# Mode products moved to the end of a layer, their evictions shared, and a scan that reads turned tiles

## The edit

First program: `mix()` leaves the start of a layer; `mix_next()` computes the next layer's mode products at the end of the present one, ahead of TensorE's jump. Half of the ten tiles go to `ga` tiles, which ScalarE evicts; matmuls of the fifth mode group are laid between those of the pairs. Two of the five tiles of the first `turn_d` of a layer go to ScalarE as well. In layer 0 the second half of `project_coords` of the next group moves behind `forward_w`. Second program: B and du are turned once a block so that tokens lie on partitions; ScalarE scales the turned du by a column of B (eight operations of 128x128 a state), TensorE turns the product back into PSUM (eight transposes of 128x128), and the scan reads it there. VectorE's product L1355 and the spread of B's row are gone; `hs` becomes two buffers.

```diff
 # TensorE, first program
-                def mix():
+                def mix_next():
...
+                    for p in range(2):
+                        pairs = [(ev_tile(), ga_tile()) for _ in range(2)]
+                        third = ev_tile() if p else ga_tile()
+                        passed()
+                        for a, pair in enumerate(pairs):
+                            k0 = MIX_K * a
+                            for k in range(MIX_K):
+                                for jj, ps in enumerate(pair):
...
+                                    if k == MIX_K - 1:
+                                        last.then_inc(ga_ready if jj else ev_ready, 1)
...
+                                if k % 2:
+                                    done = a == 1 and k == MIX_K - 1
+                                    fifth(third, MIX_K * p, (MIX_K * a + k) // 2,
+                                          (ev_ready if p else ga_ready) if done else None)
                 def turn_d(g):
                     for i in range(TURN_D):
-                        ps = ev_tile()
+                        shared = g == 0 and i % 2
+                        ps = ga_tile() if shared else ev_tile()
...
                 if kind != "first":
-                    mix()
-                    pe.wait_ge(ev_taken, ev0 + MIX_T + 1)
+                    pe.wait_ge(ev_taken, ev0 + MIX_V + 1)
+                    pe.wait_ge(ga_taken, ga0 + MIX_S + 1)
+                    passed()
                     v_at = inverse_h(turn_d(0))
...
+                    if ahead:
+                        project_coords(g + 1, range(NB // 4))
                     y_at = forward_w(g)
+                    if ahead:
+                        project_coords(g + 1, range(NB // 4, NB // 2))
...
                     forward_h(y_at)
+                mix_next()
 # ScalarE, first program
                 if kind != "first":
+                    for kg, k0 in [(1, 0), (1, MIX_K), (KG - 1, 0), (3, 0), (3, MIX_K)]:
...
+                        act.activation(s[:, 1, :, :, 1], z[:, :, :, 0], ACT.Copy, scale=-1.0)
+                        act.activation(s[:, 1, :, :, 0], z[:, :, :, 1], ACT.Copy)
+                        act.activation(s[:, 0], z, ACT.Copy).then_inc(ga_taken, 1)
 # TensorE, second program
+                for j, (c, n) in enumerate(rows):
+                    last = pe.matmul(psB[0:n, DS * j:DS * j + DS], u[:, c:c + n], xproj[:, DTR:DTR + DS],
+                                     start=True, stop=True)
...
+                for j, (c, n) in enumerate(rows):
+                    last = pe.transpose(psA[0:n, P * j:P * j + P], du[:, c:c + n], ident[:, :])
...
-                            wait(hc_ready if (i - 3) % 2 else b_used, (i - 3) // 2 + 1)
+                            wait(hc_ready if (i - 3) % 2 else scanned, (i - 3) // 2 + 1)
+                        if which == 0:
+                            wait(b_scaled, DS * s + n + 1)
+                            stand_alone(pe)
+                            for j, (c, m) in enumerate(rows[:len(rows) // scans(w)]):
+                                last = pe.transpose(slots[i % 3][:, m * j:m * j + m], b_du[n % 2][0:m, j, :],
+                                                    ident[0:m, 0:m])
+                            last.then_inc(S_(bc_ready), 1)
+                            return
 # ScalarE, second program
+                    for j, at in enumerate(blocks):
+                        ins = act.activation(b_du[i % 2][0:tp, j, :], du_t[0:tp, at, :], ACT.Copy,
+                                             scale=b_t[0:tp, at, n:n + 1])
+                    ins.then_inc(S_(b_scaled), 1)
 # VectorE, second program
-                        dve.tensor_tensor(flat(dbu, w), flat(slots[2 * i % 3][0], w, slots[2 * i % 3][1]),
-                                          piece(du, w, s), ALU.mult).then_inc(S_(b_used), 1)
...
-                            dve.tensor_tensor_scan(hs[:, :], decay[i % 2][:, :], dbu[:, :], 0.0, ALU.mult, ALU.add)\
+                            dve.tensor_tensor_scan(state[:, :], decay[i % 2][:, :], at[0][:, at[1]:at[1] + HB], 0.0,
+                                                   ALU.mult, ALU.add).then_inc(S_(scanned), 1)
```

More of the change, by code:

```diff
@@ L155, in fno_program @@
         TURN_D, INV_T, TURN_X, FWD_W, FWD_H, MIX_T = 5, 8, 8, len(FWD_C), 2, KG * M // MIX_K
-        MIX_PAIRED = MIX_T // KG * (KG - 1)
         TURN_V = TURN_S = TURN_X // 2
         INV_V = INV_S = INV_T // 2
+        MIX_V = MIX_S = MIX_T // 2
+        TURN_D0 = 3
         EV_FIRST = NG * (TURN_V + FWD_W + FWD_H)
-        EV_MID = MIX_T + NG * TURN_D + NG * (INV_V + TURN_V + FWD_W + FWD_H)
-        EV_LAST = MIX_T + NG * TURN_D + INV_V + (NG - 1) * INV_T + NG * (TURN_V + 1)
+        EV_MID = MIX_V + TURN_D0 + (NG - 1) * TURN_D + NG * (INV_V + TURN_V + FWD_W + FWD_H)
+        EV_LAST = MIX_V + TURN_D0 + (NG - 1) * TURN_D + INV_V + (NG - 1) * INV_T + NG * (TURN_V + 1)
         EV_CHUNK = EV_FIRST + (LAYERS - 1) * EV_MID + EV_LAST
         GA_FIRST = NG * (NB + TURN_S)
-        GA_MID = NG * (NB + TURN_S + INV_S)
+        GA_MID = MIX_S + TURN_D - TURN_D0 + NG * (NB + TURN_S + INV_S)
         G1_T = 16
-        GA_LAST = INV_S + NG * (NB + TURN_S + G1_T)
+        GA_LAST = MIX_S + TURN_D - TURN_D0 + INV_S + NG * (NB + TURN_S + G1_T)
         GA_CHUNK = GA_FIRST + (LAYERS - 1) * GA_MID + GA_LAST
@@ L277, in chunk_loads @@
                 for l in range(1, LAYERS):
-                    sp.wait_ge(ev_taken, chunk * EV_CHUNK + EV_FIRST + (l - 1) * EV_MID + MIX_T + 1)
+                    sp.wait_ge(ev_taken, chunk * EV_CHUNK + EV_FIRST + (l - 1) * EV_MID + MIX_V + 1)
                     load_mix(l)
                 if more:
-                    sp.wait_ge(ev_taken, chunk * EV_CHUNK + EV_FIRST + (LAYERS - 1) * EV_MID + MIX_T + 1)
+                    sp.wait_ge(ev_taken, chunk * EV_CHUNK + EV_FIRST + (LAYERS - 1) * EV_MID + MIX_V + 1)
                     load_mix(0)
@@ L305, in run @@
             def run(kind, chunk, ev0, ga0, layer):
-                n = {"ev": 0, "ga": 0}
+                n = {"ev": 0, "ga": 0} if kind == "first" else {"ev": MIX_V, "ga": MIX_S}
                 def ev_tile():
@@ L320, in ga_tile @@
                     return ga[i % N_GA]
[L322 to L328, removed]
                 def ga_pair():
@@ L340, in passed @@
                     pe.nop().then_inc(wait_passed, 1)
-                def mix():
[L345 to L367, removed]
-                        ps = ev_tile()
-                        passed()
[L370 to L376, removed]
@@ new lines, in mix_next, with fifth @@
+                def mix_next():
+                    nonlocal ev0, ga0
+                    ev0, ga0 = (ev0 + EV_FIRST, ga0 + GA_FIRST) if kind == "first" else (ev0 + EV_MID, ga0 + GA_MID)
+                    n["ev"] = n["ga"] = 0
+                    to = 0 if kind == "first" else layer + 1
+                    pe.wait_ge(mixw_in, (chunk * LAYERS + to + 1) * (16 * J))
+                    def fifth(ps, k0, k, signal=None):
+                        for jj in range(2):
+                            h = slice(HALF * jj, HALF * jj + HALF)
+                            last = pe.matmul(ps[h, MIX_N * k:MIX_N * k + MIX_N], mix_w[h, (KG - 1) * M + k0 + k, :],
+                                             S[h, 0, KG - 1, :, 2 * (k0 + k):2 * (k0 + k) + 2], start=True, stop=True)
+                        if signal is not None:
+                            last.then_inc(signal, 1)
+                    for p in range(2):
+                        pairs = [(ev_tile(), ga_tile()) for _ in range(2)]
+                        third = ev_tile() if p else ga_tile()
+                        passed()
+                        for a, pair in enumerate(pairs):
+                            k0 = MIX_K * a
+                            for k in range(MIX_K):
+                                for jj, ps in enumerate(pair):
+                                    row = slice(HALF * jj, HALF * jj + HALF)
+                                    for cc in range(2):
+                                        kg = 2 * p + (jj ^ cc)
+                                        last = pe.matmul(ps[HALF * cc:HALF * cc + HALF, MIX_N * k:MIX_N * k + MIX_N],
+                                                         mix_w[row, kg * M + k0 + k, :],
+                                                         S[row, 0, kg, :, 2 * (k0 + k):2 * (k0 + k) + 2],
+                                                         start=True, stop=True)
+                                    if k == MIX_K - 1:
+                                        last.then_inc(ga_ready if jj else ev_ready, 1)
+                                if p == 0 and a == 0 and k == 0:
+                                    pe.matmul(pair[0][:, 0:MIX_N], ident[0:CH, :], dc_bias[:, bass.ds(to, 1), :]
+                                              .rearrange("p a b -> p (a b)"), start=False, stop=True,
```

(123 more changed lines are left out.)

## What the kernel has to compute

```python
for sw, cw, cb in layers:                       # 4 layers, 32 channels, 20x20 modes
    x_ft = jnp.fft.rfft2(x, norm='ortho')
    out = jnp.einsum('bixy,ioxy->boxy', x_ft[:, :, :M1, :M2], sw)     # mode products
    x1 = irfft2(out placed in the low modes)
    x2 = jnp.einsum('bchw,oc->bohw', x, cw) + cb
    x = gelu(x1 + x2)
...
def step(h, inp):                               # selective scan, 128 channels x 16 states
    d_t, b_t, c_t, u_t = inp
    h = jnp.exp(d_t[..., None] * A) * h + (d_t * u_t)[..., None] * b_t[:, None, :]
    y = jnp.einsum('bdn,bn->bd', h, c_t)
```

## Where the time went without the edit

| what | value |
|---|---|
| time, median of 3 runs | 6896.04 us (6884.74 to 6897.04) |
| profiled execution, its time | 6885.17 us |
| its span | 6881.6 us |
| TensorE busy | 5915.5 us (86%) |
| VectorE busy | 3200.5 us (47%) |
| ScalarE busy | 2176.8 us (32%) |
| GpSimd busy | 1098.3 us (16%) |

### Profiler output for the unedited kernel

One profiled execution on the slowest core, in us unless ns is written; L12 is line 12 of the kernel. 1 busy time (PEld: TensorE's weight loads), 2 busy tenths in 40 slices (PEclk: granted clock), 3 DMA queues, 4 the chain that ended last, 5 costly groups with the idle time before them and its releaser, 6 DMA issues. The chain is left out here.

```text
span 6881.6 us, 232189 instructions
## 1 busy us (share of the span) xinstructions
PE 5915.5 (86%) x99784; PEld 4433.7 (64%) x99784; DVE 3200.5 (47%) x5006; ACT 2176.8 (32%) x3333; POOL 1098.3 (16%) x1048
## 2 busy tenths in 40 slices
PE   5999899998999998999899998999995676767768
PEld 4887788688868876886788688868872232222223
DVE  2444444344434443443444344434443839475673
ACT  2223322432342334224322522342232122222313
POOL 3220222021111212220222021112200000000000
PEclk9999999998998999999999998999997888877877
DMA  2111101111101011111111111101101000000000
GB/s 30 13 13 13 17 13 13 16 15 15 20 9 22 12 13 17 13 12 13 17 13 13 16 15 20 14 6 22 12 3 19 0 7 0 0 7 0 4 0 4
DMA packets 442548, 82.96 MB, mean 12 GB/s; under 512 B 437304, under 2 KB 437576, under 8 KB 441416
## 3 DMA queue, kind: packets, MB, share of 16 engines
q1 hardware_dynamic: 441544, 67.56, 8.0%
HBM read 63.31 MB, written 4.23 MB: 10 GB/s over the span
## 5 line engine op out<-in xcount | busy, mean ns | idle before, releaser
L215 POOL COPY x_T<-x_X 128x512 f32<-128x512 f32 x1024 | 1069.1, 1102 | 3949.3 <-ACTq L697 3707.0
L583 DVE COPY x_X<-ev 128x512 f32<-128x512 f32 x640 | 442.8, 692 | 1308.9 <-PE ev L447 1146.0
L692 ACT ACTIVATE x_X<-ga 128x512 f32<-128x512 f32 x1280 | 751.8, 598 | 803.4 <-PE ga L429 689.0
L677 ACT ACTIVATE V<-ga 104x512 f32<-104x512 f32 x416 | 248.4, 597 | 2001.1 <-PE ga L398 2001.1
L429 PEld LDWEIGHTS ga<-pw_rhs,x_X 64*64 64x64 f32 x32768 | 604.4, 135 | 300.7 <-issue 300.0
L398 PE MATMUL ev<-inv_h,D 104*104 104x128 f32 x4864 | 622.6, 277 | 37.4 <-DVE D L583 36.4
L583 DVE COPY V<-ev 104x512 f32<-104x512 f32 x608 | 420.6, 692 | 475.4 <-PE ev L398 475.4
L429 PE MATMUL ga<-pw_rhs,x_X 64*64 64x64 f32 x32768 | 601.7, 219 | 24.4 <-issue 21.8
L398 PEld LDWEIGHTS ev<-inv_h,D 104*104 104x104 f32 x4864 | 563.8, 172 | 74.7 <-DVE D L583 68.1
L459 PEld LDWEIGHTS ev<-dft_consts,x_T 128*64 128x64 f32 x16384 | 575.5, 137 | 51.6 <-issue 51.6
L459 PE MATMUL ev<-dft_consts,x_T 128*64 128x80 f32 x16384 | 594.9, 233 | 14.3 <-POOL x_T L215 13.0
(11 more groups left out here) (172 smaller groups left out, 6792.0 us busy)
## 6 DMA issues: line engine op xcount, KB each, us to landing
mix_w<-in_sw SPq DMA_DIRECT2D x128, 400.0 KB, 7.3
coords<-in_coords SPq DMA_DIRECT2D x64, 96.0 KB, 2.1
maps<-Y SPq DMA_DIRECT2D x128, 16.0 KB
raw<-maps SPq DMA_DIRECT2D x8, 256.0 KB, 3.4
out<-out_t SPq DMA_DIRECT2D x8, 256.0 KB, 3.1
w<-in_w SPq DMA_DIRECT2D x3, 512.0 KB, 6.8
fc_rhs<-in_fc_w SPq DMA_DIRECT2D x32, 0.4 KB
dft_consts<-in_dft SPq DMA_DIRECT2D x1, 336.0 KB
```

Source lines behind the costliest of these rows:

```text
L215: pool.tensor_copy(x_T[:, :, H * bc + h0:H * bc + h0 + 16].rearrange("p c (s n) -> p c s n", n=2), blocks.rearrange("p (s a n c) -> p a c ...
L583: dve.tensor_copy(dst, src).then_inc(ev_taken, 1)
L677: act.activation(V[0:HALF + KR, :, 4 * i:4 * i + 4], ga[m % N_GA][0:HALF + KR, :].rearrange("p (c n) -> p n c", n=P), ACT.Copy)\
L692: x_new = act.activation(blocks.rearrange("p (s a n) -> p s a n", s=8, a=2)[:, :, bc, :], ga[n % N_GA][:, :].rearrange("p (s n) -> p s n", ...
```

## On the chip

Faster: a run takes 4.7% less time than it did.

The kernel takes 6571.6 us (median of 4 runs, 6565.23 to 6580.28) where the kernel before took 6896.54 us in the same comparison: ratio 0.953, 95% interval 0.9511 to 0.9549, or 325 us less. The forecast was 6617 us.

A forecast was written before the change was run, and what follows sets the result against it. TensorE was taken to bound the first program except at layer starts (VectorE's evictions), VectorE the second until TensorE takes over. 6896 - 224 - 55 gave about 6617 us, in 8 of 10 cases between 6500 and 6740 us.

The forecast's parts named there:

- 224 us at the layer starts: First program: 7 us less at each of 32 layer boundaries, from shared evictions, shared first turns and the moved jump.
- 55 us in the second program: Scan: 0.7 us less for each of 128 states, 87 us, against 32 us for new heads of four blocks.
- the rest is VectorE's ten evictions: Layer start, products to turns: 14.6 us against 6.5 us of matmuls; sharing evictions brings some 9.5 us, 5 us less.
- The jump's own wait: TensorE's "issue" ahead of the products, 3.7 us for each of 32 layers; 1 us saved by hiding it under evictions.
- Sharing two evictions of the first turns: Layer start: two of the first five turns' evictions shared with ScalarE, another 1 us or so less.
- TensorE becomes the limit: Scan state: VectorE needs 3.6 us, TensorE some 4.0 us at its high clock; 4.2 us allowed, from 4.88 us.
- The feared other way: TensorE's clock stays low through the scan: state about 7.3 us, kernel about 7014 us; slower by over 0.2% given 0.04.
- The price of the new head: Second program, each of four blocks: turns of du, two copies and a first scaling cost 8 us, 32 us in all.

## Looking back

### Why the prediction was right, and where its reasons were not

The forecast was 6617 us, 279 us less, from 224 us at the layer starts and 55 us in the second program. Measured were 325 us less: 147 at the layer starts, 74 in layer 0, 103 in the second program. Direction and range held, but the largest term had the wrong reason, one was left out, and the scan's was too small. That the first program's 215 us came so near the forecast 224 us is luck: the layer starts gave two thirds of it, and layer 0, which was not in the sum, the rest.

**What made the kernel faster.** Three separate things. First, the mode products no longer run right behind TensorE's jump. Before, TensorE idled 4.37 and 1.91 us around its jump in a middle layer, the granted clock fell to 0.50 (1.2 GHz), and the products ran at that level; with the products put back in the old place and everything else as changed, the kernel lost 152 us (ratio 0.9751 against 0.953), and the products of a layer behind the jump took 15.65 us, at 0.50, instead of about 10 us at 1.00. Of the 147 us, 133 us were saved at the 16 of 32 layer starts that had a jump ahead. The move gave this only together with the fifth mode group laid between the pairs: with that group put behind the pairs the clock fell again as it began (0.53 over 4.9 us), and the kernel lost 87 us. How much of the 87 us is the clock stays open. Second, the scan lost one VectorE operation in three; with a product of that size put back a state went from 3.61 us to 4.87 us. Third, the split of layer 0's projection, which undone alone cost 91 us by ratios and 9 us a chunk in the trace. The parts are not to be added up from these runs: each comparison carries some 12 us of uncertainty, and the parts depend on one another.

On the first, the Trainium skill ("TensorE: Matmul & The Clock Gate", section "HAM oscillation — how this bites in real kernels") describes a kernel in which a wait ahead of every tile's work makes that work start at the low clock each time. This case's traces agree: products at 0.50 behind the jump, at 1.00 where the jump follows them.

**The step that failed: "the rest is VectorE's ten evictions".** The prediction saw 14.6 us from products to turns, 6.5 us of matmuls at the rate of the first 127, took the difference for VectorE, and expected 9.5 us with the evictions shared, 5 us less. Measured from the first product to the first turn were 13.2 us after the change against 16.0 us before, 2.7 us less, and four fifths of that at starts with a jump ahead (17.9 to 13.6 us). At starts without one, like the one it had read, the change gave 1.1 us (14.0 to 12.9 us). The rate did not hold: in the 14.57 us that it had read TensorE was busy for 11.79 us at a granted clock of 0.62 on average, and VectorE for 9.26 us; through the products of a middle layer behind a jump TensorE was busy for 13.54 of 16 us at 0.50, and VectorE for 8.99 us. Sharing the evictions gave nothing that can be measured: with products at the end and the fifth group behind them, the kernel with shared evictions had a ratio of 0.9657 and one with all ten on VectorE 0.9624. With the fifth group between the pairs this comparison was not run. In the old place sharing and laying the fifth group between, together, took a layer start from 32.21 to 31.87 us. So most of the missing time was TensorE's own work at half its clock, and not its wait for VectorE.

**The jump's own wait.** TensorE's "issue" ahead of the products was counted as 3.7 us for each of 32 layers, 1 us of it as saved under the evictions. It stood at the 16 starts behind a jump, about 6 us each: 3.6 us more ahead of the products than at other starts (4.33 against 0.76 us), and 1.8 us among them. Behind the products it is one wait, 1.3 us more than at other starts (3.51 against 2.17 us), since there TensorE waits for the last evictions anyway. This hiding, which the prediction named, saved 2.2 us a jump, and the second pause of 1.8 us no longer came. But the waits that every start has grew by 1.2 us (from 0.76 and 1.16 to 0.96 and 2.17 us). Net, all these waits came to 0.8 us less for each of 32 starts, near the 1 us counted. The larger part of the 4.6 us, 3.5 us, is the products themselves, which are done sooner.

**Sharing two evictions of the first turns.** About 1 us was expected; the stretch from turns to inverse became 0.26 us shorter (13.70 to 13.44 us). No run changes this sharing alone, so its worth stays open.

**Layer 0 was left out of the sum.** The prediction said nothing of the split of the projection around the forward transform. It was worth 74 us by the trace, a third of what the first program gained: TensorE had waited for ScalarE within each group's eight tiles, 5.2 us for what takes 1.9 us twice when it is split.

**The scan's state was mis-sized.** The step was "TensorE becomes the limit", 4.0 us of work and 4.2 us allowed. Eight turns take 0.88 us from their start to that of the spread of C, and the spread's two matmuls follow each other so that it takes about 0.43 us, not 1.0 us: the rate of the float32 adding was applied to a bf16 spread that runs at twice that. TensorE, busy for 13.16 of 14.43 us in four states, still waits for VectorE in each. VectorE stays the limit at 3.6 us, with ScalarE close behind (13.84 us of the same 14.43). From first to last scan a block took 37.3 us less, 149 us in four blocks, where 87 us were forecast. The feared other way, a low clock through the whole scan, did not come: the granted clock over the scans was 0.96. Where the adding did take 3.64 us, once in a block, VectorE waited and the state took 4.77 us. The price of the new head was nearly right: from du to the first scan VectorE now idles 12.78 us where it went on after 1.4 us, and from one block's last scan to the next block's first the time grew by 9 us (8 forecast). The tail, which has a head and 16 states of its own, grew by 9 us, which was not in the sum. 149 less 4 x 9 to 10 and 9 makes the 103 us.

### What to carry to other kernels

A long wait can cost twice: itself, and the clock of the work that comes next. So put an unavoidable one (here a loop's jump) ahead of the cheapest work and not ahead of the densest, and where the engine would wait anyway. Before taking a stretch for eviction-bound, set the matmuls' rate in that stretch beside the granted clock there; TensorE that is busy at half speed looks like TensorE waiting for someone. Price every piece of a change that touches the limiting engine, the small ones too: the few lines on layer 0 brought nearly a quarter of the gain.

### What was not expected of the hardware

TensorE's jump in a loop over a long body left it idle for about 4.4 us and, eight matmuls on, another 1.9 us, both shown as "issue". With the fifth group alone behind the pairs, an idle stretch of 1.32 us was followed by a granted clock of 0.53 in that group. In the changed kernel, with that group laid between, the longest pause among the products was 0.9 to 1.6 us at every start, and the low clock within them 0.26 us on average. So the length of the pause alone does not decide; what does was not shown. The scan ran as fast with its second operand in PSUM (2.28 us) as with both in SBUF (2.29 us).
